# Ten tiles of early loads for the last stage, ten pairs of rows in flight, a ring of four tiles

## What was changed

Ten tiles are loaded early instead of six: four into a smaller ring `yl` (`RC` 6 to 4), six into the space that the weights of experts 0 to 23 hold until then (`spent`). Only the four ring tiles are used again: tiles 10 to 13 follow tiles 0 to 3, and tile 14 onwards follows the tile four before it. `xt` holds ten pairs instead of six (`RX`). The list entries behind the last real tile name experts 24 to 31 instead of 0 to 31.

```diff
-                    nc.gpsimd.iota(iota_x[:, :], [[0, NL // E], [1, E]], base=0, channel_multiplier=0).then_inc(iotas_set, 1)
+                    nc.gpsimd.iota(iota_x[:, :], [[0, NL // TOP_K], [1, TOP_K]], base=E - TOP_K, channel_multiplier=0).then_inc(iotas_set, 1)
...
-            RX, RI, RC = 6, 12, 6
+            RX, RI, RC = 10, 12, 4
...
-            yl_in = [sem(f"yl_in{i}") for i in range(RC)]
+            tile_f16 = 2 * TOP_K * D
+            assert tile_f16 <= (E - TOP_K) * min(GU, D)
+            spent = [wgu[:, part, half, 0:tile_f16] for part in range(2) for half in range(KT)]
+            spent += [wdn[:, part, 0:tile_f16] for part in range(2)]
+            rows_of = [yl[i][:, :, :] for i in range(RC)]
+            rows_of += [w.bitcast(F32).rearrange("p (r d) -> p r d", r=TOP_K) for w in spent]
+            FIRST = len(rows_of)
+            yl_in = [sem(f"yl_in{i}") for i in range(FIRST)]
+
+            def home(t):
+                return t if t < FIRST else (t - FIRST) % RC
+
+            def uses(t):
+                return 2 if t < FIRST else 3 + (t - FIRST) // RC
...
-                        for t in range(RC):
-                            sp.dma_start(yl[t][:, ranks, :], ytab_all[t * P * TOP_K:(t + 1) * P * TOP_K, :].rearrange(
+                        for t in range(FIRST):
+                            sp.dma_start(rows_of[t][:, ranks, :], ytab_all[t * P * TOP_K:(t + 1) * P * TOP_K, :].rearrange(
                                 "(p r) d -> p r d", r=TOP_K)[:, ranks, :]).then_inc(yl_in[t], 16)
-                    for t in range(RC, NT):
-                        sp.wait_ge(sum_step, 2 * (t - RC) + 1)
-                        sp.wait_ge(half_made, t - RC + 1)
-                        sp.dma_start(yl[t % RC][:, :, :], ytab_all[t * P * TOP_K:(t + 1) * P * TOP_K, :].rearrange(
-                            "(p r) d -> p r d", r=TOP_K)).then_inc(yl_in[t % RC], 16)
+                    for t in range(FIRST, NT):
+                        last_user = home(t) if t < FIRST + RC else t - RC
+                        sp.wait_ge(sum_step, 2 * last_user + 1)
+                        sp.wait_ge(half_made, last_user + 1)
+                        sp.dma_start(rows_of[home(t)], ytab_all[t * P * TOP_K:(t + 1) * P * TOP_K, :].rearrange(
+                            "(p r) d -> p r d", r=TOP_K)).then_inc(yl_in[home(t)], 16)
...
-                        pe.wait_ge(yl_in[t % RC], 16 * (t // RC + 2))
+                        pe.wait_ge(yl_in[home(t)], 16 * uses(t))
...
-                            last = nc.tensor.matmul(y_ps[t % 2][:, 0, :], ident32[:, :], yl[t % RC][:, r, :],
+                            last = nc.tensor.matmul(y_ps[t % 2][:, 0, :], ident32[:, :], rows_of[home(t)][:, r, :],
...
-                        b = t % RC
-                        dve.wait_ge(yl_in[b], 16 * (t // RC + 2))
+                        rows = rows_of[home(t)]
+                        dve.wait_ge(yl_in[home(t)], 16 * uses(t))
...
-                        nc.vector.tensor_tensor(yv[:, :, :], yl[b][:, 4:6, :], yl[b][:, 6:8, :], ALU.add).then_inc(sum_step, 1)
+                        nc.vector.tensor_tensor(yv[:, :, :], rows[:, 4:6, :], rows[:, 6:8, :], ALU.add).then_inc(sum_step, 1)
```

## The computation

```python
x = x + jnp.tanh(g_xattn[0]) * _L0_xattn_ref(_layernorm(x, axis=-1), ctx_2048, ctx_2048)
x = x + jnp.tanh(g_ffn[0]) * _L0_ffn_ref(_layernorm(x, axis=-1), L0_ffn_gate_w, L0_ffn_w_gate, L0_ffn_w_up, L0_ffn_w_down)

# _L0_ffn_ref, x of T = 4096 rows, K = 8, E = 32, INTER = 96:
probs = jax.nn.softmax(x @ gate_w, axis=-1)
w, sel = jax.lax.top_k(probs, K)
w = w / jnp.sum(w, axis=-1, keepdims=True)
...
xg = x_pad[t_slot].reshape(E, C, H)          # the rows of each expert
g = jnp.einsum('ech,ehi->eci', xg, w_gate)
u = jnp.einsum('ech,ehi->eci', xg, w_up)
y = jnp.einsum('eci,eih->ech', jax.nn.silu(g) * u, w_down).reshape(E * C, H)
out = jnp.zeros((T + 1, H), x.dtype).at[t_slot].add(w_slot[:, None] * y)
```

## Baseline

| | before |
|---|---|
| median of 3 runs | 879.57 us (877.68 to 880.53) |
| profiled execution, its own time | 880.42 us |
| its span in the profile | 878.6 us |
| busy PE, DVE, ACT, POOL | 78%, 81%, 65%, 62% |
| loads `yl<-ytab` | 12 early pieces and 26 whole tiles |
| DMA over the span | 202.63 MB, mean 231 GB/s |

### Profiler output for the unedited kernel

How to read it: one execution, slowest core, us unless ns; L and a number is a source line. 1 busy time by engine, 2 the same in 40 slices (tenths; PEclk the granted TensorE clock), 3 DMA queues, 4 the chain that set the end, 5 groups by cost and what they waited for, 6 DMA issues and landing times.

```text
span 878.6 us, 27031 instructions
## 1 busy us (share of the span) xinstructions
PE 687.4 (78%) x7391; PEld 550.2 (63%) x7391; DVE 708.2 (81%) x2214; ACT 569.9 (65%) x1475; POOL 544.2 (62%) x586
## 2 busy tenths in 40 slices
PE   3877777877877725205999999999999999968776
PEld 2655565665656624004787787788888777757554
DVE  7777899999999947772888888888888888867876
ACT  5877987887878826363777777777777777750000
POOL 3067747777777777780777777677777677770000
PEclk9998555555555555556999999999999999998999
DMA  8645656877663365694777777777777777798997
GB/s 236 185 158 186 192 178 224 263 253 236 196 219 140 122 211 182 217 279 128 211 224 221 222 222 216 220 222 228 225 226 226 225 221 224 224 357 341 422 422 321
DMA packets 138606, 202.63 MB, mean 231 GB/s; under 512 B 50656, under 2 KB 114144, under 8 KB 135136
## 3 DMA queue, kind: packets, MB, share of 16 engines
q1 hardware_dynamic: 106880, 118.15, 45.6%
q0 software_dynamic: 26112, 77.63, 23.4%
q10 hardware_dynamic: 5472, 5.13, 1.8%
HBM read 114.07 MB, written 86.77 MB: 229 GB/s over the span
## 4 chain that ended last, share of the span: by engine, by line
PE 43%; DMA 6%; DVE 4%; issue 2%; ACTq 1%; ACT 0%; DVEq 0%; SPq 0%
PE gu_ps L1115 20%; PE y_ps L1136 10%; PE xT_ps L1104 7%; DMA yl<-ytab 5%; PE hT_ps L1126 4%; PE y_ps L1162 1%; DVE yv L1275 1%; DVE xs L1282 1%; DVE ysum L1280 1%; DMA ytab<-yb,ids 1%; DVE ysum L1277 1%; ACTq L1194 0%; ACTq L1195 0%; DVE yb L1255 0%; ACT hb L1184 0%
## 5 line engine op out<-in xcount | busy, mean ns | idle before, releaser
L1293 POOL DMA_INDIRECT ytab<-yb,ids x288 | 277.8, 965 | 115.2 <-issue 80.3
L1030 POOL DMA_INDIRECT xg<-xrow,slots x256 | 257.7, 1007 | 129.0 <-issue 72.8
L1115 PE MATMUL gu_ps<-wgu,xT 128*128 x1728 | 193.0, 249 | 8.9 <-issue 1.8
L1115 PEld LDWEIGHTS gu_ps<-wgu,xT 128*128 128x128 f16 x1728 | 129.2, 97 | 69.0 <-issue 46.6
L561 ACT ACTIVATE pr<-sc,nmax 128x64 f32<-128x64 f32 x512 | 125.3, 339 | 0.9 <-DVE nmax L700 0.9
L1136 PE MATMUL y_ps<-wdn,hT 96*128 x864 | 118.2, 272 | 0.1
L1104 PE MATMUL xT_ps<-identh,xt 128*128 128x128 f16 x1152 | 89.2, 221 | 34.7 <-DMA xt<-xg 34.7
L1184 ACT ACTIVATE hb<-hf,wfac 128x192 f16<-128x192 f32 x144 | 65.5, 455 | 67.2 <-DVE hf L1240 67.2
L1240 DVE SCALAR_TENSOR_TENSOR hf<-gu_ps,xt,sg 128x96 f32<-128x96 f32 x288 | 83.5, 314 | 20.2 <-issue 19.4
L1255 DVE COPY yb<-y_ps 128x512 f32<-128x512 f32 x144 | 98.4, 683 | 0.8 <-PE y_ps L1136 0.8
L1104 PEld LDWEIGHTS xT_ps<-identh,xt 128*128 128x128 f16 x1152 | 75.3, 99 | 35.6 <-DMA xt<-xg 35.5
(11 more groups left out here) (186 smaller groups left out, 1075.7 us busy)
## 6 DMA issues: line engine op xcount, KB each, us to landing
xt<-xg SPq DMA_DIRECT2D x282, 152.0 KB
yl<-ytab SPq DMA_DIRECT2D x26, 1024.0 KB, 13.6
cdup<-in_ctx_dram SPq DMA_DIRECT2D x64, 128.0 KB
stage<-in_L_ffn_w_gate_dram SPq DMA_DIRECT2D x16, 384.0 KB, 5.3
stage<-in_L_ffn_w_up_dram SPq DMA_DIRECT2D x16, 384.0 KB, 4.4
stage<-in_L_ffn_w_down_dram SPq DMA_DIRECT2D x16, 384.0 KB, 5.0
xg<-zrow SPq DMA_DIRECT2D x32, 152.0 KB
ytab<-yb,ids POOLq DMA_INDIRECT x288
```

What stands on the lines that cost most here:

```text
L1030: nc.gpsimd.indirect_dma_start(xg, bass.IndirectOffsetOnAxis(ap=slots[b][:, j % 2, c:c + 1], axis=0), xrow[:, j % XR, :], None).then_inc(s ...
L1115: last = nc.tensor.matmul(gu_ps[b][:, t * GU:(t + 1) * GU], xT[b][:, t, src + half, :], wgu[:, part, half, bass.ds(at, GU)], start=(i == 0 ...
L1293: nc.gpsimd.indirect_dma_start(ytab_all, bass.IndirectOffsetOnAxis(ap=ids[q % RI][:, t:t + 1], axis=0), yb[r][:, t, :], None).then_inc(yb_ ...
```

## A guess before measuring

The prediction took PE to bound the expert loop and DMA the last stage. It added 4.5 us for the loop's start and 6 us for the last stage to 879.6 us, giving 890 us, range 883 to 895.

## On the chip

The kernel now needs 0.72% more time.

The changed kernel took 886.23 us in the median (885.46 to 889.02, 6 runs) against 880.07 us (877.68 to 883.01, 6 runs) for the kernel before: a ratio of 1.0072, 95% interval 1.0055 to 1.009, that is 6.2 us slower. The profiled execution took 885.96 us with a span of 884.2 us.

The account below looks back on a forecast made before the run.

Parts of the forecast that it names:

- The start of the loop costs 4.5 us: Expert loop start: ten ScalarE row loads instead of six before its first eviction shift the PE bound loop by 4.5 us.
- Deeper flight of rows gives the loop nothing: Expert loop: more pairs of rows in flight buy nothing, as PE is 97% busy while the loop runs.
- The dip behind the early tiles can be won, 2.5 us: Last stage, 792 to 800 us: early loads can win the low DMA share before later loads, some 2.5 us.
- The extra pieces delay tile 0 by 7.5 us: Last stage: four extra first pieces go ahead of tile 0's second piece, completing it about 7.5 us later, near 799.5 us.
- The ring of four leaves the queue empty for some 8 us: Last stage: load 14 needs tile 10's space, summed at about 826 us, so the queue idles some 8 us.
- The last stage as a whole, 6 to 8 us: Last stage: last sum at 881.8 us against 873.6, 8 us later, perhaps 6 if the latency overlaps better.
- The way to the other side: Whole kernel: 876.5 us if ring loads never find the queue empty and the loop's start hides extra issues; faster given 0.07.

Follow-up runs that it names:

- the split start: Changed kernel, but ScalarE issues the second tile of only the first six pairs and SP both tiles of pairs 6 to 9: 883.38 us, ratio 1.0026.

## Afterwards

### Why the prediction held its direction and missed a term

The forecast was 890 us, 10.4 us above the kernel before, in a range of 883 to 895 us, with slower at 0.88. The changed kernel took 886.23 us against 880.07 us: slower by 6.2 us, inside the range, and less than forecast.

The main cause is that six of the ten early tiles are not used again, so the queue of loads runs empty until the first used space comes free. With all ten spaces used again and nothing else different, the kernel took 877.33 us, 0.9966 of the kernel before instead of 1.0072. A second cost is the start of the expert loop, about 4 us. A gain of about 5 us, which the forecast did not have, hides part of both.

- **The start of the loop costs 4.5 us.** Right in kind, a little large. ScalarE issues one row load of each pair in flight ahead of its first eviction, which PE waits for. With six loads the eviction stood 6.0 us behind the first load, with ten 10.1 us, so four more took 4.1 us. With ScalarE issuing six again and SP the other four, the kernel fell from 1.0072 to 1.0026 of the time before, 4.0 us (2.9 us between the medians). A load took ScalarE 1.0 to 1.1 us; its DMA instruction itself took 0.35 us of that. Moving the four to SP saved the path just this issue time. The page "DMA: Bandwidth & Descriptors" of the Trainium skill says, in its section "Issuing engines are not separate DMA queues", that spreading transfers over engines shares the same 16 DMA engines; its table of advice ("Rules for kernel authors") adds that it only saves issue time. The trace agrees: that time was worth 4.0 us here, as it stood on the path.
- **Deeper flight of rows gives the loop nothing.** Right for the expert loop: from the first row load to the last hidden row it took 382.7 us with six pairs and 382.7 us with ten pairs and the split start. But the step stopped there, and this is where the sum lost a term. SP issues the row loads and the early pieces in one order. With six pairs in flight its last row load waits for a pair six from the end, until 769.9 us, and the first piece can only go behind it, at 770.6 us. The kernels with ten pairs show that the results it needs have landed some 7 us sooner: there SP is free four pairs sooner, and the piece went out 18.7 us before the end of the loop instead of 11.6 us. The transfers have room there (DMA share 0.73 to 0.76 in the loop of the kernel before). Held back to 11.5 us by one wait, the kernel with the split start went from 883.38 us to 888.01 us; that is 4.6 us for this term. (In the profiles the last stage is 5.3 us longer and the loop 1.7 us. The profiled execution with the wait took 889.92 us, 1.9 us over its median; why the loop is longer in it stays open.) Ten pairs in flight with six early tiles and a ring of six took 1.0002 of the time before: the late start and the early pieces cancel.
- **The dip behind the early tiles can be won, 2.5 us.** Right in the changed kernel: the DMA share of 0.66 and 0.73 in the 8 us before the later loads became 1.01 to 1.07. But the ten tiles alone did not win it. With six pairs in flight and the rest of the change kept, the share fell to 0.54 in 804 to 808 us, 1.8 us of transfer time; how much the earlier pieces do for it was not measured by itself. Where every early space was used again and ten pairs were in flight, ten early tiles took 877.33 us and six 881.16 us.
- **The extra pieces delay tile 0 by 7.5 us.** With six pairs in flight, so at the same issue times as before, tile 0 was complete at 801.24 us instead of 791.96 us: 9.3 us, the term was a little small. The page "DMA: Bandwidth & Descriptors" of the Trainium skill says in "Queues, rings and completion order" that each DMA engine takes the descriptors of a ring in order. The trace fits that: the second piece of tile 0 (256 KB), issued at 783.84 us behind ten first pieces, left the tile complete only 17.4 us later, where the shortest landing of a whole tile of 1 MB took 4.9 us.
- **The ring of four leaves the queue empty for some 8 us.** Right: tiles 4 to 9 free no space that is filled again, load 14 waits for tile 10, and DVE, at 2.23 us a tile, reaches tile 10 at 823.07 us. The DMA share was 0.30, 0.15 and 0.78 in 816 to 828 us, 7.1 us lost by the share and 8.8 us by the bytes. With all ten spaces used again it was 1.01 to 1.04 there and the kernel gained 9.3 us (8.9 us between the medians).
- **The last stage as a whole, 6 to 8 us.** With six pairs in flight, which takes the other two terms away, the kernel took 888.45 us, 7.7 us over the kernel before by the ratio. The term was right; the 6 us that went into the sum were its lower end. Its path came out too: tile 10 was forecast at 826 us and the last sum at 881.8 us, measured were 826.36 and 881.78 us. Some luck is in this. Tile 0 was 1.7 us later than named, and from the named 799.5 us tile 10 would have followed at 824.6 us by the pace before (5.0 us to tile 1, then 2.23 us each), so the two slips cancel.

The sum on what was measured is 4.0 us for the start and 7.7 us for the stage, less 4.6 us for the earlier pieces: 7.1 us against 6.2 us. With 5.1 us for the pieces (888.45 less 883.38) it is 6.6 us, but that figure comes from the same runs as the other two terms, so it checks little. The forecast of 890 us was only 4 us too high in part by luck: taking the lower end of the stage made up 1.7 us of the gain that it did not have.

The way to the other side was named at 876.5 us; 879.6 less the 2.5 us of the dip is 877.1 us. Neither of its two conditions held: the queue ran empty, and the start of the loop was not hidden.

Of the 9.3 us gained by using all ten spaces again, the bytes that the queue did not move account for 8.8 us. In the profile of the changed kernel another 1.1 us stand in its last seven tiles, where one landed late and PE worked through the next at a granted clock of 0.50 (1.2 GHz); how often that happens was not measured.

### What to carry to other kernels

When buffers are added for the first fill of a ring, see which of them are filled again: a space used once feeds the consumer and then leaves the producer without a target, and the queue runs dry while the consumer works through the spaces that are not filled again. And look at who issues: a queue that issues two streams in program order delays the second by the waits of the first, so a deeper ring of the first can pay where its own stage does not need it, while the time of every issue that an engine puts ahead of its first useful instruction is paid about in full where the chain that sets the time waits for that instruction, as here (4 us for four loads).

### What the runs showed of the hardware

In the changed kernel with six pairs of rows in flight, the issue of a piece, 0.5 to 0.8 us in the median, took up to 6.24 us for pieces of 256 KB while part of the ten pieces of 768 KB was still on its way: four of them held SP for 10.22 us (786.27 to 796.49 us), and 9.20 us in the run in which a wait held the first pieces back. In the kernel with the same ten pieces sent out 5.4 us earlier, four took 2.75 us. In the first two runs the small pieces followed 13.6 and 13.4 us behind the first large one, in the last 20.5 us. So SP was held in its issues where it issued sooner behind the ten large pieces; what holds it is not shown. The transfers stayed busy meanwhile (share 1.01 to 1.04 in 784 to 800 us), and SP had no other work.

Two lines of the trace with six pairs in flight, the instructions on `ytab` (duration ns min/median/max of the issues):

```profile
L1102 SPq DMA_DIRECT2D yl<-ytab x8: 319/478/947, 770.3 to 785.3; - x8
L1102 SPq DMA_DIRECT2D wgu<-ytab x8: 506/816/6237, 772.4 to 794.9; - x8
```
